# A new order for the attention loop of a gated Flamingo layer

### What is the reference?

```python
x = x + tanh(g_xattn[0]) * xattn(layernorm(x), ctx, ctx, Wq, bq, Wk, bk, Wv, bv, Wo, bo)
x = x + tanh(g_ffn[0]) * ffn(layernorm(x), Wg, W1, b1, W2, b2)
# x: 32 x 112 x 256, ctx: 32 x 375 x 128, 16 heads of 16
# xattn: softmax((q Wq + bq)(k Wk + bk)^T / 4) (v Wv + bv), heads joined, Wo + bo
# ffn: 8 experts, each takes its 896 best tokens by sigmoid(x Wg); gelu(x W1 + b1) W2 + b2,
#      weighted by the gate and added back to the tokens' rows
```

### What was edited?

The three engines' orders of the loop are rewritten. On TensorE the products of P with the values stand in two groups: quad 0 in step 8, and quads 1, 2 and 3 together at the end of step 11; before they stood alone in steps 4, 7, 10 and in step 1 of the next turn. The scores for the maxima are placed around single pieces. The transposes of x2 move from step 6 to 8, the output product from 8 to 9, the logits from step 11 to step 1 of the turn after, the transposes of the maxima from 7 to 6. On ScalarE the copies of O and of the keys, values and logits move, with two key copies in step 0 and two in step 9. On VectorE the 14 links of the layer norm are spread one to three at a time between the maxima, the first three at the end of the turn and the others in the next one, and the reciprocal of the denominators is parted from the normalisation by a link. P gets a third buffer, which lies over the room of the prologue's input tiles xin.

```diff
+        room = sb("room", [128, 16 * D])
+        xin = [room[0:LQ, i * 4 * D:(i + 1) * 4 * D].rearrange("p (b d) -> p b d", b=4) for i in range(4)]
         P = [sb(f"P{i}", [128, 3, 4 * LQ]) for i in range(2)]
+        P.append(room[:, 0:12 * LQ].rearrange("p (c n) -> p c n", c=3))
-        S_HEADS = [[8], [9], [10, 11], [12, 13], [14], [15], [0, 1], [2], [3], [4, 5], [6], [7]]
-        A_PIECES = [(2, v_copied, 2, 2, 1), (5, cct_copied, 0, 1, 1), (6, xt_copied, -1, 1, 1), (8, wo_read, 0, 1, 1),
-                    (11, lg_copied, -1, 1, 1)]
-        B_PIECES = [(3, ot_used, 0, 1, 1), (5, v_copied, 2, 2, 2), (7, mt_copied, 2, 1, 1), (9, ct_copied, 6, 1, 1)]
+        A_PIECES = [(1, lg_copied, -2, 1, 1), (2, v_copied, 2, 2, 1), (6, cct_copied, 0, 1, 1), (8, xt_copied, -1, 1, 1),
+                    (9, wo_read, 0, 1, 1)]
+        B_PIECES = [(3, ot_used, 0, 1, 1), (5, v_copied, 2, 2, 2), (6, mt_copied, 2, 1, 1), (9, ct_copied, 6, 1, 1)]
...
         # ScalarE, after scores(m + 1, u) in each step
+                    if u == 0 and live(m):
+                        act.wait_ge(o_ready, m + 1)
+                        act.activation(O[:], pO[:, 0:4 * LQ], ACT.Copy).then_inc(o_copied, 1)
+                    if u == 0 and live(m + 5):
+                        k_part(m + 5, 0, 0)
                     if u == 0 and live(m - 2):
                         act.wait_ge(lg_ready, m - 1)
                         act.activation(T.lg[:, (m - 2) * NE:(m - 1) * NE], pM[0][0:LQ, 0:NE], ACT.Copy).then_inc(lg_copied, 1)
-                    if u % 2 == 1 and live(m + 5):
-                        k_part(m + 5, *divmod(u // 2, 3))
-                    if u == 2 and live(m):
-                        act.wait_ge(o_ready, m + 1)
-                        act.activation(O[:], pO[:, 0:4 * LQ], ACT.Copy).then_inc(o_copied, 1)
-                    if u == 3 and live(m + 2):
+                    if u == 0 and live(m + 5):
+                        k_part(m + 5, 0, 1)
+                    if u == 2 and live(m + 2):
                         values(m + 2, 0)
+                    if u == 4 and live(m + 5):
+                        k_part(m + 5, 0, 2)
...
+                    if u == 7 and live(m + 5):
+                        k_part(m + 5, 1, 0)
...
+                    if u == 9 and live(m + 5):
+                        k_part(m + 5, 1, 1)
+                        k_part(m + 5, 1, 2)
...
         # VectorE
+                maxima_of(m + 2, 8)
+                links(m - 1, 3, 6)
+                maxima_of(m + 2, 9)
+                links(m - 1, 6, 7)
+                maxima_of(m + 2, 10, 11)
+                links(m - 1, 7, 9)
+                maxima_of(m + 2, 12, 13)
+                if live(m):
+                    denominators(m)
+                links(m - 1, 9, 10)
+                if live(m):
+                    normalise(m)
+                links(m - 1, 10, 11)
+                maxima_of(m + 2, 14, 15)
+                links(m - 1, 11, 12)
+                if live(m + 2):
+                    max_parts(m + 2)
+                links(m - 1, 12, 13)
+                maxima_of(m + 3, 0, 1)
+                links(m - 1, 13, 14)
+                maxima_of(m + 3, 2, 3, 4, 5)
+                if live(m):
+                    residual(m)
+                maxima_of(m + 3, 6)
+                links(m, 0, 3)
+                maxima_of(m + 3, 7)
...
         # TensorE, after scores_t(m + 1, u) in each step
-                    if u == 1 and live(m):
-                        weighted(m, 3)
-                    if u in (4, 7, 10) and live(m + 1):
-                        weighted(m + 1, (u - 4) // 3)
...
+                    if u == 8 and live(m + 1):
+                        weighted(m + 1, 0)
...
                     if u % 2 == 0 and live(m + 5):
                         keys(m + 5, *divmod(u // 2, 3))
...
+                    if u == 11 and live(m + 1):
+                        for quad in range(1, 4):
+                            weighted(m + 1, quad)
```

More of the change, by code:

```diff
@@ L79, in attention @@
         negb = sb("negb", [128, 128], BF16)
-        xin = [sb(f"xin{i}", [LQ, 4, D]) for i in range(4)]
+        room = sb("room", [128, 16 * D])
+        xin = [room[0:LQ, i * 4 * D:(i + 1) * 4 * D].rearrange("p (b d) -> p b d", b=4) for i in range(4)]
         xst = [sb(f"xst{i}", [LQ, 4, 6]) for i in range(2)]
@@ L284, in scores @@
                 act.wait_ge(t_ready, 12 * b + u + 1)
-                act.activation(P[quad % 2][:, c, :], pT[u % 2][:, 0:4 * LQ], ACT.Exp).then_inc(exp_done, 1)
+                act.activation(P[(4 * b + quad) % 3][:, c, :], pT[u % 2][:, 0:4 * LQ], ACT.Exp).then_inc(exp_done, 1)
             def k_part(b, t, part):
@@ L358, in _ @@
                         act.activation(T.lg[:, (m - 2) * NE:(m - 1) * NE], pM[0][0:LQ, 0:NE], ACT.Copy).then_inc(lg_copied, 1)
-                    if u % 2 == 1 and live(m + 5):
-                        k_part(m + 5, *divmod(u // 2, 3))
-                    if u == 2 and live(m):
-                        act.wait_ge(o_ready, m + 1)
-                        act.activation(O[:], pO[:, 0:4 * LQ], ACT.Copy).then_inc(o_copied, 1)
-                    if u == 3 and live(m + 2):
-                        values(m + 2, 0)
-                    if u == 6 and live(m):
+                    if u == 0 and live(m + 5):
+                        k_part(m + 5, 0, 1)
+                    if u == 2 and live(m + 2):
+                        values(m + 2, 0)
+                    if u == 4 and live(m + 5):
+                        k_part(m + 5, 0, 2)
+                    if u == 5 and live(m + 2):
+                        values(m + 2, 1)
+                    if u == 5 and live(m):
                         act.wait_ge(cct_ready, m + 1)
                         act.activation(ccT[:], pM[0][:, 0:2 * LQ], ACT.Copy).then_inc(cct_copied, 1)
-                    if u == 6 and live(m + 2):
-                        values(m + 2, 1)
-                    if u == 7 and live(m - 1):
+                    if u == 7 and live(m + 5):
+                        k_part(m + 5, 1, 0)
+                    if u == 7 and live(m + 2):
+                        m_copy(m + 2)
+                    if u == 8 and live(m - 1):
                         act.wait_ge(xt_ready, m)
                         act.activation(x2T[:], pM[0][:, 0:2 * LQ], ACT.Copy).then_inc(xt_copied, 1)
-                    if u == 8 and live(m + 2):
-                        m_copy(m + 2)
-                    if u == 10 and live(m + 6):
+                    if u == 9 and live(m + 6):
                         ct_copy(m + 6)
+                    if u == 9 and live(m + 5):
+                        k_part(m + 5, 1, 1)
+                        k_part(m + 5, 1, 2)
         @block.vector
@@ L427, in max_parts, with denominators @@
                 dve.tensor_tensor(mm[:, 1, :], nm[:], mm[:, 0, :], ALU.subtract).then_inc(m_split, 1)
+            by_head = pM[1][0:LQ, 0:512].rearrange("p (k j w) -> p k j w", k=4, j=4)
+            def denominators(b):
+                dve.wait_ge(ot_ready, b + 1)
+                dve.reciprocal(rd[:], by_head[:, :, :, DK]).then_inc(rd_ready, 1)
             def normalise(b):
-                dve.wait_ge(ot_ready, b + 1)
-                src = pM[1][0:LQ, 0:512].rearrange("p (k j w) -> p k j w", k=4, j=4)
-                dve.reciprocal(rd[:], src[:, :, :, DK]).then_inc(rd_ready, 1)
+                src = by_head
                 dve.wait_ge(rd_ready, b + 1)
@@ L473, in layernorm @@
                 ins.then_inc(x2_ready if k == 13 else ln, 1)
-            LN_AT = {10: (0, range(0, 3)), 11: (0, range(3, 6)), 0: (-1, range(6, 9)), 1: (-1, range(9, 12)),
-                     2: (-1, range(12, 14))}
             x_statistics(0)
@@ L521, in _, with maxima_of, links @@
             for m in range(FIRST, LAST):
[L522 to L525, removed]
+                def maxima_of(b, *heads):
                     if live(b):
-                        for h in S_HEADS[u]:
+                        for h in heads:
                             score_max(b, h)
[L529 to L537, removed]
+                def links(b, k0, k1):
+                    if live(b):
+                        for k in range(k0, k1):
+                            layernorm(b, k)
+                maxima_of(m + 2, 8)
[24 more added lines that the diff above has]
+                maxima_of(m + 3, 7)
         @block.gpsimd
@@ L635, in weighted @@
                         last = pe.matmul(pO[VW * j:VW * (j + 1), quad * LQ:(quad + 1) * LQ], V[b % 2][0:n, c, 4 * quad + j, :],
-                                         P[quad % 2][0:n, c, j * LQ:(j + 1) * LQ], start=(c == 0), stop=(c == 2),
+                                         P[(4 * b + quad) % 3][0:n, c, j * LQ:(j + 1) * LQ], start=(c == 0), stop=(c == 2),
                                          skip_group_check=True)
@@ L742, in _, with maxima_of @@
             for m in range(FIRST, LAST):
+                def maxima_of(b, *heads):
+                    if live(b):
```

(71 more changed lines are left out.)

### What did one profiled run look like?

One profiled execution on the slowest core, in us unless ns is written; L12 is line 12 of the kernel. 1 busy time (PEld: TensorE's weight loads), 2 busy tenths in 40 slices (PEclk: granted clock), 3 DMA queues, 4 the chain that ended last, 5 costly groups with the idle time before them and its releaser, 6 DMA issues. The chain is left out here.

```text
span 977.9 us, 22405 instructions
## 1 busy us (share of the span) xinstructions
PE 863.9 (88%) x8427; PEld 671.0 (69%) x8427; DVE 706.1 (72%) x1931; ACT 606.9 (62%) x1300; POOL 231.5 (24%) x197
## 2 busy tenths in 40 slices
PE   5898999999999999999988400499999999999995
PEld 3546777777777777777766300388988888898884
DVE  7786878788788788787786587478767667674541
ACT  2766777777777777777756210184765847566471
POOL 5740000000000000000000130226555646554403
PEclk9999999999999999999999755599999999999998
DMA  8835465575574565665631210316254352534203
GB/s 189 194 66 121 115 162 137 121 171 130 128 169 116 144 161 124 144 153 123 137 78 31 69 37 0 110 48 146 50 129 109 81 134 45 133 74 121 33 6 38
DMA packets 96210, 104.63 MB, mean 107 GB/s; under 512 B 11744, under 2 KB 92272, under 8 KB 96112
## 3 DMA queue, kind: packets, MB, share of 16 engines
q1 hardware_dynamic: 84128, 88.50, 36.2%
q0 software_dynamic: 10752, 14.69, 8.8%
q10 hardware_dynamic: 1232, 0.12, 0.1%
HBM read 39.60 MB, written 14.68 MB: 56 GB/s over the span
## 5 line engine op out<-in xcount | busy, mean ns | idle before, releaser
L420 DVE TENSOR_REDUCE a_nm<-a_pS 112x1 f32<-112x375 f32 x512 | 266.7, 542 | 78.3 <-PE a_pS L624 74.0
L285 ACT ACTIVATE a_P<-a_pT 128x448 f32<-128x448 f32 x384 | 209.1, 546 | 124.5 <-PE a_pT L618 123.7
L1408 PE MATMUL e_p<-w2hl,e_hh 128*128 128x512 f32 x448 | 159.7, 397 | 0.0
L624 PE MATMUL a_pS<-a_kst,a_qst 96*112 96x375 bf16 x512 | 153.2, 336 | 5.0 <-DVE a_nm L420 4.5
L618 PE MATMUL a_pT<-a_qst,a_kst 98*128 98x112 bf16 x1536 | 139.4, 213 | 1.6 <-issue 1.6
L618 PEld LDWEIGHTS a_pT<-a_qst,a_kst 98*128 98x128 bf16 x1536 | 107.4, 99 | 42.8 <-issue 10.8
L1410 PE MATMUL e_p<-w2hl,e_hl 128*128 128x256 f32 x448 | 125.1, 279 | 0.0
L982 POOL MEMSET r_factors<- 128x1 f32 x15 | 0.6, 101 | 494.6 <-POOLq L62 494.3
L1239 POOL DMA_INDIRECT out_dram<-e_y,e_idx x56 | 89.4, 1596 | 112.9 <-ACT e_y L1268 107.4
L1312 DVE TENSOR_TENSOR e_hl<-e_hid,e_hh 128x384 fp32r<-128x384 f32 (+1 forms) x128 | 77.9, 623 | 51.8 <-ACT e_hh L1263 43.8
L293 ACT ACTIVATE a_kp<-a_pK,a_bk 128x375 bf16<-128x375 f32 x180 | 102.5, 570 | 0.0
(11 more groups left out here) (201 smaller groups left out, 1420.4 us busy)
## 6 DMA issues: line engine op xcount, KB each, us to landing
a_kst<-a_kp SPq DMA_DIRECT2D x192, 192.0 KB, 3.7
w<-in_L_ffn_W_dram SPq DMA_DIRECT2D x16, 1024.0 KB
a_qst<-a_qp SPq DMA_DIRECT2D x96, 112.0 KB, 3.8
a_craw<-in_ctx_dram SPq DMA_DIRECT2D x32, 128.0 KB
a_xin<-in_x_dram SPq DMA_DIRECT2D x8, 448.0 KB, 5.9
a_xb<-in_x_dram SPq DMA_DIRECT2D x32, 112.0 KB, 3.2
out_dram<-a_x SPq DMA_DIRECT2D x32, 112.0 KB, 2.4
xn_scratch<-a_x SPq DMA_DIRECT2D x32, 112.0 KB, 2.7
```

The source lines that it names most:

```text
L285: act.activation(P[quad % 2][:, c, :], pT[u % 2][:, 0:4 * LQ], ACT.Exp).then_inc(exp_done, 1)
L420: dve.tensor_reduce(nm[:, h:h + 1], pS[h % 2][0:LQ, 0:LK], AXX, ALU.max, negate=True).then_inc(s_used, 1)
L624: pe.matmul(pS[h % 2][0:LQ, 0:LK], q_of(b, slice(0, ROWS), h), kst[b % 4][0:ROWS, h, 0:LK], start=True, stop=True).then_inc(s_ready, 1)
L1408: pe.matmul(p2[g % 2][:], hh[:, f, rows], T.w2hl[r % 2][:, f].rearrange("p q d -> p (q d)"), start=(f == 0), stop=(f == 7), skip_group_che ...
```

### How fast was the old version?

| | before |
|---|---|
| median of 3 runs | 978.83 us |
| the profiled execution | 979.6 us |
| its span | 977.9 us |
| PE busy | 863.9 us (88%) |
| PEld busy | 671.0 us (69%) |
| DVE busy | 706.1 us (72%) |
| ACT busy | 606.9 us (62%) |
| POOL busy | 231.5 us (24%) |

### Faster or slower?

The kernel now needs 2.3% less time.

The kernel takes 954.88 us (median of 4 runs, 953.22 to 956.52) where the one before took 978.93 us in the same session: a ratio of 0.9765, 95% interval 0.9753 to 0.9777, 24 us less. The profiled execution took 953.22 us, its span is 950.7 us.

What follows compares the result with a forecast made beforehand. The prediction took TensorE to bound attention's loop. Per turn, 0.6 us of edges plus 0.2 of waits less 0.1 for the group gave 0.7, 20 us over about 28 turns: 978.8 - 20 = 959 us, between 947 and 973.

Steps and rivals of the forecast that it cites:

- The sum of the prediction: Attention's loop: edges and small waits saved, less the new group's cost, give 0.7 us a turn, 20 us over about 28 turns.
- TensorE sets the pace: Steady attention loop: TensorE busy 14.74 of 14.85 us a turn; work moved only on VectorE and ScalarE costs nothing unless TensorE waits.
- Two of four entries and exits go: TensorE's passes over quads of P: quads 1, 2 and 3 back to back save about 0.6 us a turn.
- About 0.2 us a turn of small waits go: TensorE's loop: spread links, later logits and transposes set further apart remove about 0.2 us of small waits a turn.
- The new group makes TensorE wait at most 0.1 us for the exponential of step 11: Quad 3 waits for ScalarE's exponential, now behind two key copies; 0.1 us a turn taken back.
- 28 turns and little beside: The gain counts over about 28 full turns, 20 us, with little change in prologue, drain and experts.
- The strongest way to a slower kernel: ScalarE holds exponentials 1 and 10 behind key products and copies, TensorE waits each turn: 0.3 us net, 988 us; slower: 0.09.

### Why was the prediction right, and in which steps it was not?

The main cause, outright: TensorE sets the pace of attention's loop, and one turn of it fell from 14.85 to 14.09 us; on average over 27 turns from 14.83 to 14.06 (from 109.32 to 509.62 us before, from 106.31 to 485.95 after). About a third of that, 0.25 us, is one change less between products with 32 columns of weights and the others; two thirds, 0.5 us, are waits that TensorE no longer has, above all one of 0.46 us for ScalarE's copy of the keys. The sum of the prediction, 0.7 us a turn, came near by luck: it had the first at 0.6 and the second at 0.2, and the two misses cancel.

**TensorE sets the pace, and the other engines' moved work is free as long as TensorE doesn't wait.** It held: VectorE (0.84 busy in 250 to 410 us) and ScalarE (0.80) are still below TensorE.

**Two of four entries and exits go, 2 x (0.14 to 0.17 + 0.17) = 0.6 us a turn.** The mechanism was right, the count and the size were not. With a single score product put into the group of three, which splits it without adding a wait, the kernel took 961.7 us in place of 954.9, and its turn 14.28 us in place of 14.09: 0.19 us, or 0.23 with the 0.04 us of waiting that the split took away. Two things missed. The first is the price. The 0.17 us for which a weight load stood idle were taken as lost at each edge, but a quad alone lasts 0.72 us and one inside the group 0.60, so leaving costs 0.12; and of the four old entries, all behind score products, two cost 0.14 and two 0.09 to 0.10. The second is the count. The transposes of the maxima, with 32 columns of weights as well, stood behind one of the four old passes, which so left after 0.60 us; the change moves them to a place of their own, where they pay 0.09 us to enter (the key products ahead of them take 0.72 in place of 0.63). Four runs of such products became three, not two. Added up over one turn of each kernel (302.34 to 317.19 us before, 303.59 to 317.76 after), passes, entries and these transposes took 0.47 + 2.74 + 0.15 = 3.36 us before and 0.18 + 2.68 + 0.09 + 0.16 = 3.11 after: 0.25 us, 8 us in 32 turns, not 19.

That such a change costs something also stands in the Trainium skill, TensorEngine Tiling (Array Packing), Key Properties: changing the tiling mode drains TensorE. The rows agree: the products with the values use 128 x 32 tiles, their neighbours of full width do not, and the gap of 0.2 us in all is at the edges of a group and not between its quads. It is not the change from bf16 to fp32, for a score product takes 0.16 us ahead of fp32 products of full width too (304.37 to 304.53 before the change). That it is the mode and not something else at the edge was not tested.

**About 0.2 us a turn of small waits go.** It was too little: the rest of the turn fell from 11.49 (14.85 - 3.36) to 11.06 us (14.17 - 3.11) in the same two turns, and by 0.08 more in the others, which last 14.09 us, so by 0.5 us. It lay where the first key product of an item, 0.32 us late, waited for ScalarE's copy of the last key part of the item before, and where the score product ahead of it came 0.14 late, behind a reduction of VectorE's; the key product had to wait for the copy in any case. The prediction named the links, the logits and the transposes for this term, and not these key copies. That moving the key copies is what took the wait away is read from the traces; no run moved them alone. VectorE's part is small: with its old order put back in the new kernel, links in threes, it took 959.3 us, 4.4 more.

**The new group makes TensorE wait at most 0.1 us for the exponential of step 11.** It held: the wait is 0.04 us. But the edge is narrower than it was told. The group is just long enough: with one of its three quads moved out to step 9 the kernel took 978.7 us, and moved to step 8 972.2 us, for then quad 3 came 1.24 us behind quad 2 in place of 0.64. The prediction counted the group as a burden, in which the others starve. It is also what covers the two key copies that ScalarE does ahead of the last exponentials.

**What it left out.** It added the gain of the group and the gain of the order as if each stood by itself. The group alone in the old order was slower than the kernel before (994.2 us), because the single passes had covered waits there; the new order with four single passes in steps 8, 9, 10 and 1 was slower as well (1002.2 us), because TensorE then waited for exponentials behind the key copies.

**28 turns and little beside.** Over 27 turns the loop gained 20.7 us (27 x 0.77), as the sum had it. Outside them it gained too, against "little change": 1.8 us over the last three turns (34.98 to 33.18 us), and 2.2 us until the first transposes of O, of which up to 1.7 can come from 3.4 us at a granted clock of 0.50, which of the two traces only the one before has. So 954.9 in place of 959.

**The strongest way to a slower kernel** named the right engine: key copies on ScalarE that hold exponentials back. In the kernel after they reach TensorE a little, for 0.07 to 0.08 us a turn behind the two key copies at its start and 0.04 in the group; with a quad taken out of the group, or with no group, they cost 0.6 us a turn and more.

### What carries over to other kernels?

On an engine that runs one fixed order, a piece of work is also the cover for somebody else's latency, so before moving it ask what wait it hides where it stands and what it will hide where it goes. Price a change between kinds of products by the distance between starts, with and without it, not by idle weight loads, and count every product of the narrow kind, also the small ones that ride on a neighbour. Grouping in the old order lost 17 us here, the new order without its group (in the one placement that was run) 25, and together they gained 24: when the parts of a schedule are timed one at a time, a loss doesn't condemn the part.

### What did the runs show of the hardware?

Going from full-width products to those with 32 columns of weights and back cost TensorE 0.2 to 0.26 us at a granted clock of 1.00 (2.4 GHz): 0.08 to 0.09 us to enter behind the transposed scores, 0.09 to 0.14 behind a score product, 0.09 to 0.12 to leave, and 0.17 with the stretch of the fp32 transposes that followed in one run. Twenty-four products of 32 columns flow at 0.60 us a quad with no loss between quads, even where the buffer and the weights change, and a small product of 32 columns in another type (bf16) directly behind them brings no exit of its own. A weight load shown idle for 0.17 us overstates the loss at such an edge: the quad that leaves is only 0.12 us longer.
